# Scores and attention without the 64x64 block over the diagonal, query x state on 16 tiles of TensorE

### Which function is being tuned?

```python
# B, S, HIDDEN, HEADS, HEAD = 16, 512, 512, 16, 32; INNER = 2048
q = _xpos(split(_layernorm(x)), downscale=False)
k = _xpos(split(ctx), downscale=True)                # split: heads of 32
v = split(ctx)
D = where(n >= m, gammas ** (n - m), 0)              # n: query, m: key
scores = einsum('bhsd,bhtd->bhst', q, k) * D[None]
x = x + einsum('bhst,bhtd->bhsd', scores, v).transpose(0, 2, 1, 3).reshape(B, S, 512)

h = _act_quant(_layernorm(x))                        # max |h| of each row -> 8-bit steps
gate = silu(h @ _weight_quant(w_gate).T)             # weights -> {-1, 0, 1} * mean |w|
up = h @ _weight_quant(w_up).T
x = x + _act_quant(gate * up) @ _weight_quant(w_down).T
```

### What does the change do?

The score matrix of a tile holds keys by queries. Of each head the 64 later keys are no longer multiplied with the 64 earlier queries, except that for tile 0 all scores are still written once. For head groups 2 and 3 the two halves of the keys are exchanged: context, key tables and mask are loaded that way, so that in these groups the early keys lie on partitions 64 to 127. Scores are matmuls with 64 keys (128 queries for early keys, 64 for late ones); attention takes all 128 keys for the late queries and 64 keys for the early ones. The attention result of head j in group g goes to column group j ^ g and bank g, so query x state uses all 16 tiles of 32x32; the transpose back undoes the exchange by its output pattern. The state product moves to the end of the step before, into PSUM of the up projection, and is done for the last chunk as well; VectorE adds it up at the start of a step. The context comes in three transfers instead of one. The loop is gone: all programs are written out.

Left out of the diff: the same change of the class for tiles and of its callers (without the loop's index), and the early steps of VectorE.

```diff
@@ -29,62 +30,49 @@
...
-def steps(eng, one, end=NT + 2):
-
-    for s in range(-LAG - 1, FIRST):
-        one(Tile(None, s))
-    with eng.Fori(0, LOOPS) as i:
-        for u in range(FIRST, FIRST + BODY):
-            one(Tile(i, u))
-    for s in range(FIRST + BODY * LOOPS, end):
-        one(Tile(None, s))
+def steps(one):
+
+    for s in range(-LAG - 1, NT + 2):
+        one(Tile(s))
 
 
 def retention_bitffn_kernel(nc, x, ctx_in, w_gate_t, w_up_t, w_down_t, tables, causal, out):
@@ -134,7 +122,7 @@
         qT, kT = qkT[:, 0], qkT[:, 1]
         sm = sb("sm", [P, HPG, 512])
         st = sb("st", [P, 2, P])
-        oT = sb("oT", [P, H])
+        oT = sb("oT", [P, GR, P])
         x2 = sb("x2", [P, 8, H])
         xn2 = sb("xn2", [P, H])
         xq = sb("xq", [P, H], bf16)
@@ -172,7 +160,8 @@
         gu_ps = ctx.enter_context(nc.psum_tensor("gu_ps", [P, 2, 1024], fp32))
         at_ps = ctx.enter_context(nc.psum_tensor("at_ps", [P, 4, 512], fp32))
         total_ps = gu_ps[:, 0, 0:WPARTS]
-        oT_ps, on_ps, st_ps, dn_ps = at_ps[:, 0, :], at_ps[:, 1, :], at_ps[:, 2, 0:P], at_ps[:, 0, :]
+        oT_ps, on_ps, dn_ps = at_ps[:, :, 0:P], at_ps[:, 1, :], at_ps[:, 0, :]
+        st_ps = gu_ps[:, 1, 0:P]
         qT_ps, kT_ps = at_ps[:, 2, :], at_ps[:, 3, :]
 
 
@@ -248,7 +237,10 @@
             def load_ctx(n):
 
                 wait(sp, attn_done, n.times(1, -3))
-                sp.dma_start(c_sb[:, n.k % 4, :], c_tiles[n.times(1, 0)]).then_inc(c_loaded[n.k % 4], 16)
+                tile, slot, loaded = c_tiles[n.k], n.k % 4, c_loaded[n.k % 4]
+                sp.dma_start(c_sb[:, slot, 0:H // 2], tile[:, 0:H // 2]).then_inc(loaded, 16)
+                sp.dma_start(c_sb[0:SUB, slot, H // 2:H], tile[SUB:P, H // 2:H]).then_inc(loaded, 16)
+                sp.dma_start(c_sb[SUB:P, slot, H // 2:H], tile[0:SUB, H // 2:H]).then_inc(loaded, 16)
 
             def load_tables(c, first, loaded):
                 sp.dma_start(tab[:, first:first + 2, c, :],
@@ -362,10 +353,10 @@
 
             def rotate_k(n):
                 slot = n.k % 4
-                wait(pool, c_loaded[slot], n.uses(4, 16) + 16)
-
-                wait(pool, attn_done, n.times(1, -1))
-                if n.i is None and n.k < CH:
+                wait(pool, c_loaded[slot], n.uses(4, 48) + 48)
+
+                wait(pool, state_product, n.times(1, -1))
+                if n.k < CH:
                     pool.wait_ge(ktab_loaded[n.k], 16)
                 rotate(n, c_sb[:, slot, :], kr[:, n.k % 2, :], ktmp[:, :], KCOS, KSIN, k_products, k_rotated)
 
@@ -405,7 +396,7 @@
             def copy_attn(n):
                 wait(act, attn_done, n.times(1, 1))
                 wait(act, attn_natural, n.times(1, 0))
-                a.activation(oT[:, :], oT_ps, ACT.Copy).then_inc(attn_copied, 1)
+                a.activation(oT[:, :, :], oT_ps, ACT.Copy).then_inc(attn_copied, 1)
 
             def ln1_apply(n):
                 m = n.k % 2
@@ -562,18 +553,18 @@
 
             def mask_scores(n, pair):
 
-                if n.i is None and n.k == 0:
+                if n.k == 0:
                     dve.wait_ge(causal_loaded, 16)
                 wait(dve, attn_done, n.times(1, 0))
-                wait(dve, scores_done, n.times(4, 4))
+                wait(dve, scores_done, n.times(1, 1))
                 v.tensor_tensor(sm[:, 2 * pair:2 * pair + 2, :], at_ps[:, 2 * pair:2 * pair + 2, :],
                                 causal_sb[:, :, :], ALU.mult).then_inc(masked, 1)
 
             def update_state(n):
+
                 c = n.chunk()
-                if c == CH - 1:
-                    return
-                wait(dve, state_product, n.states(c + 1))
+                wait(dve, state_product, n.times(1, 1))
+                wait(dve, attn_done, n.times(1, 0))
                 if c == 0:
                     v.tensor_copy(st[:, 0, :], st_ps).then_inc(state_updated, 1)
                 else:
@@ -607,7 +598,7 @@
 
             def scales(n):
 
-                v.tensor_scalar(sgu[:, n.k % 4, :], wdq[:, GATE:UP + 1], astep[:, n.k % 8:n.k % 8 + 1], None,
+                v.tensor_tensor(sgu[:, n.k % 4, :], wdq[:, GATE:UP + 1], astep[:, n.k % 8:n.k % 8 + 1].to_broadcast([P, 2]),
                                 ALU.mult).then_inc(gu_scales, 1)
 
             def product(t, half):
@@ -748,6 +738,8 @@
                 if early(s):
                     return early_step(s)
                 n = s + LAG
+                if n.exists():
+                    update_state(n)
                 if (n + 2).exists():
                     ln1_stats(n + 2)
                     ln1_wait(n + 2)
@@ -760,8 +752,6 @@
                     mask_scores(n, 0)
                 if s.exists():
                     product(s, 0)
-                if n.exists():
-                    update_state(n)
                 if (n - 1).exists():
                     scale_x(n - 1)
                 if s.exists():
@@ -798,8 +788,6 @@
 
             def transpose_qk(n):
                 wait(pe, q_rotated, n.times(1, 1))
-
-                wait(pe, state_updated, (n - 1).states(min((n - 1).chunk(), 2) + 1))
                 for g in range(GR):
                     last = nc.tensor.transpose(qT_ps[:, P * g:P * (g + 1)], qr[:, P * g:P * (g + 1)], ident[:, :])
                 last.then_inc(q_transposed, 1)
@@ -809,56 +797,81 @@
                                                ident[:, :])
                 last.then_inc(k_transposed, 1)
 
-            def transpose_attn(n):
-                wait(pe, attn_copied, n.times(1, 1))
+            def state(n):
+
+                slot = n.k % 4
+                wait(pe, c_loaded[slot], n.uses(4, 48) + 48)
+                wait(pe, k_rotated, n.times(1, 1))
+                if (n - LAG - 1).exists():
+                    wait(pe, prod_done, n.times(2, -2 * LAG))
                 for g in range(GR):
-                    last = nc.tensor.transpose(on_ps[:, P * g:P * (g + 1)], oT[:, P * g:P * (g + 1)], ident[:, :])
-                last.then_inc(attn_natural, 1)
+                    for j in range(HPG):
+                        head = slice(P * g + HD * j, P * g + HD * (j + 1))
+                        last = mm(st_ps[HD * j:HD * (j + 1), HD * g:HD * (g + 1)], kr[:, n.k % 2, head],
+                                  c_sb[:, slot, head], start=True, stop=True)
+                last.then_inc(state_product, 1)
+
+            def early_rows(g):
+
+                return slice(0, SUB) if g < GR // 2 else slice(SUB, P)
+
+            def late_rows(g):
+                return early_rows(g + GR // 2 if g < GR // 2 else g - GR // 2)
 
             def scores(n):
                 wait(pe, qkT_copied, n.times(1, 1))
 
-                wait(pe, attn_copied, n.times(1, 0))
                 wait(pe, x2_done, n.times(1, 0))
                 if (n - LAG - 3).exists():
                     wait(pe, y_done, n.times(1, -LAG - 2))
-                for g in range(GR):
-                    for j in range(HPG):
-                        cols, r = slice(P * g, P * (g + 1)), slice(HD * j, HD * (j + 1))
-                        done = mm(at_ps[:, j, cols], kT[r, cols], qT[r, cols], start=True, stop=True)
-                        if g == GR - 1:
-                            done.then_inc(scores_done, 1)
-
-            def state(n):
-                slot, c = n.k % 4, n.chunk()
-                wait(pe, c_loaded[slot], n.uses(4, 16) + 16)
-
-                wait(pe, masked, n.times(2, 1))
-                if c < CH - 1:
-                    for g in range(GR):
+                for g in (0, 2, 1, 3):
+                    for half in range(2):
                         for j in range(HPG):
-                            head = slice(P * g + HD * j, P * g + HD * (j + 1))
-                            last = mm(st_ps[HD * j:HD * (j + 1), HD * g:HD * (g + 1)], kr[:, n.k % 2, head],
-                                      c_sb[:, slot, head], start=True, stop=True)
-                    last.then_inc(state_product, 1)
+                            r = slice(HD * j, HD * (j + 1))
+                            rows = early_rows(g) if half == 0 else late_rows(g)
+                            first = 0 if n.k == 0 else SUB * half
+                            q = slice(P * g + first, P * (g + 1))
+                            last = mm(at_ps[rows, j, q], kT[r, P * g + rows.start:P * g + rows.stop], qT[r, q],
+                                      start=True, stop=True)
+                last.then_inc(scores_done, 1)
+
+            def attn_block(g, j):
+
+                c = j ^ g
+                return at_ps[HD * c:HD * (c + 1), g, 0:P]
 
             def attend(n):
                 slot, c = n.k % 4, n.chunk()
-                if c > 0:
-                    wait(pe, state_updated, n.states(c))
+                wait(pe, state_updated, n.times(1, 1))
                 wait(pe, masked, n.times(2, 2))
                 for g in range(GR):
                     for j in range(HPG):
```

(137 more changed lines are left out.)

16 lines of the change are left out of this document (removed).

### Where does the old version spend its time?

One profiled execution on the slowest core, in us unless ns is written; L12 is line 12 of the kernel. 1 busy time (PEld: TensorE's weight loads), 2 busy tenths in 40 slices (PEclk: granted clock), 3 DMA queues, 4 the chain that ended last, 5 costly groups with the idle time before them and its releaser, 6 DMA issues.

```text
span 1052.7 us, 27771 instructions
## 1 busy us (share of the span) xinstructions
PE 981.8 (93%) x11014; PEld 558.7 (53%) x11014; DVE 823.9 (78%) x1440; ACT 687.5 (65%) x670; POOL 624.0 (59%) x903
## 2 busy tenths in 40 slices
PE   2457899999999999999999999999999999999996
PEld 2434455555555555555555555555555555555532
DVE  4889788888787878787788877888788888787763
ACT  4785666776666666666666766676667666766562
POOL 4767557665765676567566755666576656656200
PEclk9989999999999999999999999999999999999999
DMA  9922344444443444344434443444344434442332
GB/s 365 380 66 56 78 93 103 97 102 98 94 97 91 97 102 101 92 93 104 99 95 91 106 101 92 92 106 98 91 96 97 105 97 92 99 101 59 62 75 70
DMA packets 201282, 111.34 MB, mean 106 GB/s; under 512 B 171344, under 2 KB 171344, under 8 KB 200144
## 3 DMA queue, kind: packets, MB, share of 16 engines
q1 hardware_dynamic: 201168, 109.61, 41.1%
HBM read 50.86 MB, written 16.78 MB: 64 GB/s over the span
## 4 chain that ended last, share of the span: by engine, by line
PE 87%; DVE 5%; ACT 3%; issue 2%; DMA 2%; SPq 0%; DVEq 0%; ACTq 0%
PE gu_ps L878 22%; PE gu_ps L869 20%; PE at_ps L892 20%; PE at_ps L828 7%; PE at_ps L853 5%; PE at_ps L859 4%; PE at_ps L804 3%; PE at_ps L808 3%; PE at_ps L815 3%; PE at_ps L841 2%; DMA ffn<-in_w_gate_t 1%; ACT ffn L469 1%; DVE wgu L685 1%; ACT ffn L449 1%; DVE ffn L618 1%
## 5 line engine op out<-in xcount | busy, mean ns | idle before, releaser
L449 ACT ACTIVATE ffn<-ffn,hqs 128x2048 f32<-128x2048 f32 x64 | 128.2, 2003 | 207.1 <-DVE hqs L644 207.1
L869 PE MATMUL gu_ps<-wgu,xqT 128*128 128x512 bf16 x1024 | 243.8, 381 | 9.2 <-ACT ffn L444 5.8
L878 PE MATMUL gu_ps<-wgu,xqT 128*128 128x512 bf16 x1024 | 245.3, 383 | 1.5 <-issue 1.5
L892 PE MATMUL at_ps<-stage_up 128*128 128x512 bf16 x1024 | 233.0, 381 | 4.7 <-DMA stage_up<-ffn 3.7
L569 DVE TENSOR_TENSOR sm<-at_ps,causal_sb 128x1024 f32<-128x1024 f32 x128 | 150.6, 1218 | 74.2 <-PE at_ps L828 74.2
L618 DVE TENSOR_TENSOR ffn<-gu_ps,ffn 128x1024 f32<-128x1024 f32 x128 | 156.1, 1220 | 65.9 <-PE gu_ps L878 55.3
L346 POOL TENSOR_TENSOR ve<-mv,eps 128x1 f32<-128x1 f32 x64 | 15.4, 241 | 319.5 <-DVE mv L596 319.5
L444 ACT ACTIVATE ffn<-gu_ps,sgu 128x1024 f32<-128x1024 f32 x128 | 142.1, 1111 | 60.0 <-PE gu_ps L869 56.7
L869 PEld LDWEIGHTS gu_ps<-wgu,xqT 128*128 128x128 bf16 x1024 | 99.9, 98 | 119.9 <-ACT ffn L444 19.1
L892 PEld LDWEIGHTS at_ps<-stage_up 128*128 128x128 bf16 x1024 | 100.4, 98 | 113.9 <-DMA stage_up<-ffn 4.2
L624 DVE TENSOR_REDUCE pmax<-ffn 128x1 f32<-128x1024 f32 x128 | 155.0, 1211 | 2.3
(11 more groups left out here) (78 smaller groups left out, 1285.4 us busy)
## 6 DMA issues: line engine op xcount, KB each, us to landing
x_sb<-in_x SPq DMA_DIRECT2D x64, 256.0 KB, 2.7
c_sb<-in_ctx SPq DMA_DIRECT2D x64, 256.0 KB, 2.7
out<-ffn SPq DMA_DIRECT2D x64, 256.0 KB, 2.5
tab<-in_tables SPq DMA_DIRECT2D x8, 512.0 KB, 11.6
ffn<-in_w_gate_t SPq DMA_DIRECT2D x4, 1024.0 KB, 11.9
stage_up<-in_w_up_t SPq DMA_DIRECT2D x4, 1024.0 KB, 17.7
ffn<-in_w_down_t SPq DMA_DIRECT2D x4, 1024.0 KB, 7.4
xqT<-xq SPq DMA_TRANSPOSE x64, 2.4
```

The source lines that it names most:

```text
L449: a.activation(pr[:, t.k % 2, :], pr[:, t.k % 2, :], ACT.Copy, scale=hqs[:, t.k % 2:t.k % 2 + 1], bias=MAGIC).then_inc(h_rounded, 1)
L869: last = mm(gu_ps[:, 0, 512 * c:512 * (c + 1)], xqT[:, t.k % 4, k, :], wg[:, k, 1024 * half + 512 * c:1024 * half + 512 * (c + 1)], start= ...
L878: last = mm(gu_ps[:, 1, 512 * c:512 * (c + 1)], xqT[:, t.k % 4, k, :], wu[:, k, 1024 * half + 512 * c:1024 * half + 512 * (c + 1)], start= ...
L892: last = mm(dn_ps, hqT[:, t.k % 2, k, :], wd[:, k, :], start=(k == 0), stop=(k == KB - 1))
```

### How fast was the old version?

| | |
|---|---|
| time, median of 3 runs (us) | 1057.68 (1057.05 to 1059.84) |
| profiled execution, its own time (us) | 1054.5 |
| span of its profile (us) | 1052.7 |
| TensorE matmuls busy | 981.8 us, 93% of the span, 11014 instructions |
| VectorE / ScalarE / GpSimd busy | 78% / 65% / 59% |
| TensorE on the chain that ended last | 87% |
| granted TensorE clock, mean | 0.99 |

### What was predicted before the run?

TensorE was taken as the bound where the change acts. Per tile -0.27 - 0.14 - 0.46 + 0.10 = -0.77 us, -46 us in 60 full steps, loop gaps -3.4, some 8 us taken back: 1016 us, range 1001 to 1042.

### Faster or slower?

Faster: a run takes 2.3% less time than it did.

The changed kernel takes 1034.28 us (median of 4 runs, 1031.77 to 1034.77), the kernel before 1058.59 us beside it. The ratio is 0.9766, 95% interval [0.9744, 0.9789]: 24 us less, where 42 had been forecast. The time lies within the forecast range of 1001 to 1042 us. The profiled execution of the changed kernel has a span of 1030.0 us, against 1052.7 us before.

What follows compares the result with a forecast made beforehand.

Steps and rivals of the forecast that it cites:

- the central step of the forecast: Query x state on TensorE: 16 tiles really work at once, 1.01 us falls towards 0.39, 0.6 us saved in 48 tiles.
- The step that failed: Scores and attention without the skipped block: scores 1.10 to 0.83 us, attention 0.92 to 0.78 us per tile.
- The state product, now done for the last chunk too: State product on TensorE, 0.39 us, in 16 tiles more; counted as +0.10 us per tile.
- changes of tile shape and waits for other engines: Deduction from the forecast gain: some 8 us taken back for ScalarE and VectorE waits and for changes of tile shape.
- The worry that VectorE and ScalarE would take back part of the gain: Second gate group's silu ends 0.3 us early, ScalarE just hidden; VectorE's 1.50 us idle before its second product shrinks without state.
- The loop: Gaps of TensorE at the loop's returns, 3.4 us in all, go as well.
- The start: The first 75 us, paced by weights and other engines, were to stay as they were.
- The other side: Slower case, chance 0.11: tiles on same rows don't overlap, scores take 1.65 us, 0.65 us more per step, about 1095 us.

### Why was the prediction right on the side and too large in size?

**The main cause of the gain.** TensorE bounds the kernel, and its time for query x state fell from 1.01 to 0.51 us in 48 of 64 tiles, 24 us. This was the central step of the forecast, that 16 tiles of 32x32 work at the same time where four did, and it held. With the attention result put back so that only the four diagonal tiles serve query x state, and all else of the change kept (the PSUM banks too), the time was 1055.6 us, 0.9978 of the kernel before where the changed kernel is at 0.9766: 22 us more, and the group took 1.01 us again. All other parts of the change together are worth 0.2%, since gains and losses among them cancel. The forecast had 0.39 us for query x state, the time of 32 other short instructions; it took 0.51. With whole blocks in the attention ahead of it, 32 instructions instead of 64, it took 0.47 us and its matmuls started within 270 ns instead of 311, so 0.04 us of the difference are the slow pace told below.

**The step that failed: what the skipped block saves.** The forecast scaled the 1.10 us of the scores by their columns to 0.83 us and put the attention, 0.92 us, at 0.78 us, the time of 64 instructions: 0.41 us saved per tile, some 25 us. It took the larger of two bounds, columns or number of instructions. Measured: 1.03 us for the scores and 0.96 us for the attention, 0.03 us saved. With whole blocks computed again and all else kept, the kernel took 1037.03 us, 3 us more. Two things were overlooked:

- The block was skipped by twice as many instructions, and the forecast took 12.2 ns for each of any number of them. In the scores of a tile the first 33 matmuls do start as their tiles come free, 6 to 7 ns apart within a four. After them runs of 16 to 17 ns appear, in the weight loads too: the first 32 start within 345 ns, the second 32 within 453. With the scores split into two bursts of 32 matmuls, with long ones between, the second 32 started as quickly as the first, within 346 ns. (That kernel took 1047.01 us, for the split adds changes of tile shape and a wait for the mask.) That TensorE runs out of supplied instructions is the reading that fits; the trace has no record of the supply itself, so this cause is argued and not shown.
- Columns count only ahead of that. With still more scores left out, so that the 64 instructions streamed half the columns of the whole block, the scores took 0.85 us (1021.39 us for the kernel), against 1.10 us for the whole block in 32 instructions. So within one burst one bound follows the other, and the larger of the two is not the time. For the attention, the first part of 32 instructions ran at its columns, 0.58 us; what a second tile shape adds (149 ns from the last start of the first part to the first of the second, where 35 to 36 ns lie between its fours) used up most of what it saved.

The 0.92 us of the attention were too low a start besides. In a step without a state product ahead, where the attention group itself brings the new shape, the kernel before took 1.01 us for it, in its chain of waits:

```profile
511.12 1.01 PE at_ps L853 x32
```

Where it took 0.92 us, the state product ahead of it had paid for the change.

**The rest of the sum.** The state product, now done for the last chunk too, took 0.39 us there, as forecast. (Cut down to one head of 16, it gave back only 0.21 us of that per tile and the kernel took 1029.74 us: two instructions still take 0.18 us.) Its new place cost more: behind it the gate group takes 1.83 us instead of 1.73 in every tile, 6 us in 60. The forecast had set aside 8 us for changes of tile shape and waits for other engines, so the size was near, but what was paid is tile shape: TensorE waited 2.8 us for other engines from 100 to 900 us, no more than before. The worry that VectorE and ScalarE would take back part of the gain was unfounded; the silu that had ended 0.3 us ahead of need now ends 0.76 us ahead, because the state product and the slower gate group moved the need back, and VectorE still waits before its second product. The Trainium skill says in "TensorEngine Tiling (Array Packing)", Key Properties, that changing the tiling mode drains TensorE. The trace agrees, in that away from the loop's returns a whole gate or up group behind smaller tiles takes 1.83 us and one behind 128x128 tiles 1.73 us; the drain itself has no record.

**The loop.** It was booked at 3.4 us, the idle time of TensorE before the first gate group behind its five returns, and costs 6.0: the five steps with a return are 5.96 us longer together than their like. The forecast left out 1.5 us more of idle time in the same steps, before the up group (L878); the other 1.1 us don't show as idle time. In the chain of waits of the kernel before (start us, us, what), the step with a return at 503.76 us:

```profile
503.76 0.70 issue
504.46 1.90 PE gu_ps L869 x8
```

TensorE idles for 0.70 us, and its gate group then takes 1.90 us where 1.73 is usual. The kernel before, written out and otherwise the same, took 1051.06 us, a ratio of 0.9943, 6.0 us less. The Trainium skill, "Runtime: NRT & Kernel Launch", Instruction fetch mechanics, says that a taken branch breaks the sequential prefetch of instructions and can stall the fetch. The steps with a return fit that, at 1.0 to 1.5 us more each; no run here separates the fetch from the rest of a return.

**The start.** The forecast left the first 75 us as they were. TensorE starts its first gate group at 72.1 us at the latest instead of 73.88 us. The key transposes of the fourth tile, just ahead of it, start at 70.1 us instead of 73.0; in the traces of the five variants of the changed kernel they start at 69.7 to 70.9 us, and in that of the kernel before written out at 72.9. So this part is neither chance nor the loop. Two waits in the kernel before, for the state that VectorE added up late in the early steps, are gone with the state's new place. Of the timeline before, transposes at 49.33 and 72.14 us:

```profile
49.33 1.09 PE L804 MATMUL at_ps<-ident,qr 128*128 128x128 f32 x4 [3.85 <-DVE st L580]
...
72.14 1.09 PE L804 MATMUL at_ps<-ident,qr 128*128 128x128 f32 x4 [2.74 <-DVE st L580]
```

and of the timeline after, the same transposes:

```profile
49.01 1.11 PE L792 MATMUL at_ps<-ident,qr 128*128 128x128 f32 x4 [2.30 <-POOL qr L352]
...
69.26 1.06 PE L792 MATMUL at_ps<-ident,qr 128*128 128x128 f32 x4
```

By the key transposes behind the third full step, those of tile 6 (121.36 us, before 125.54 us), the profiled execution is 4.2 us ahead. That much rests on one pair of executions: the five variants reach the same point at 122.1 to 124.1 us, the kernel before written out at 128.0 us.

The account of the profiled executions, over the 57 steps from there to the last key transposes (at 962.81 us, before 985.50 us), in us: query x state -0.50 x 43 = -21.5, loop -6.0, scores -0.07 x 57 = -4.0, attention +0.04 x 57 = +2.3, gate behind the state product +0.10 x 57 = +5.7, state product of last chunks +0.39 x 14 = +5.5; -18.0 us, where the trace has 859.96 - 841.45 = 18.5 us less. With 4.2 us at the start and nothing at the end that makes 22.7 us, the difference of the spans. The forecast had 0.77 us per tile, 46 us in 60, for scores, attention, query x state and the last chunk's product; measured are 0.07 - 0.04 + 0.38 - 0.10 = 0.31 us, some 19 us. The loop and the start gave some 7 us more than forecast. Without them the kernel would have come to about 1041 us, at the edge of the forecast range of 1001 to 1042 us, so that the range held owes something to luck. The other side, where tiles on the same rows don't overlap and the kernel slows to 1095 us, did not come: scores would have risen to 1.65 us and fell to 1.03.

### What carries over to other kernels?

Where small fp32 matmuls bound a kernel, first spread the ones that share tiles over the free tiles of the array: that halved a group here without one more instruction. Splitting matmuls to leave out masked columns doubles the instructions, and long bursts of short ones start more slowly here from about the 34th on. So price the columns, the number of instructions at the pace of a long burst and each change of tile shape (about 0.1 us) together, and take a floor from a burst as long as the one planned. A group's time includes the change of shape only if it is the one that makes the change, so look at what stands ahead of it before taking it as the price.

### What did the runs show of the hardware beyond what was expected?

- In the 64 score matmuls of a tile (fp32, with a weight load each), the first 33 start 6 to 7 ns apart where tiles are free; later on runs of 16 to 17 ns appear, and the second 32 start within 453 ns, the first within 345 ns. In 32 instructions of the shortest kind behind long ones this isn't seen (started within 263 ns, 0.39 us in all), so 12.2 ns can't be carried on to 64. The kernel before shows it too: in its attention right behind the 32 instructions of the state product, most starts within a four are 16 to 28 ns apart, and 6 to 7 ns behind long matmuls. It cost little there, since the columns set the pace from four to four (the 32 start within 829 ns and 808 ns).
- Two matmul instructions of another tile shape between 128x128 ones cost 0.18 us, and the group behind them 0.10 us more.
- Five returns of a loop over eight steps cost 1.0 to 1.5 us each, of which 0.7 to 1.3 us shows as idle time of TensorE, in two gaps.
